# The last batch's q, k and v stores issued inside the first attention, with one LayerNorm step moved and three store waits moved to the next stage

## The chip, the cores and the metric

One core of a Trainium2 chip runs the whole program in one launch. The metric is the device time of one execution in microseconds (us); lower is better. Engines: PE (TensorE), DVE (VectorE), ACT (ScalarE), POOL (GpSimd) and SP (SyncE, which here only waits and issues DMAs).

## The reference

Input x is 8 batches of 512 tokens by 256 channels. Four residual layers follow each other; the change lies in the first.

```python
def layer_1(x):                       # heads: 16 of 16 channels, causal softmax attention
    q, k, v = split(layernorm(x) @ Wqkv.T + b)
    ctx = causal_attention(q, k, v)                    # first attention
    q2 = conv1d(ctx, conv_w, taps=3) + conv_b          # over the tokens
    ctx2 = causal_attention(q2, k, v)                  # second attention, same k and v
    return ctx2 @ out_w.T + out_b
x = x + layer_1(x)
x = x + ffn(layernorm(x))             # 8 experts, each weighted by how often the gate chose it
x = x + distance_attention(layernorm(x))
x = x + ffn(layernorm(x))
```

## The kernel before

The program is a row of stages, each a block in which every engine has its own list of instructions. A block ends with a barrier: no engine starts the next stage before all five have come to the end of their list. The stages are `project_qkv` (L252), `attention` (L687), `convolve` (L1018), `attention` again, `project_out` (L1124) and `finish_layers` with the rest. There is no scheduler; the order on each engine is the order of the code, and semaphores order the engines against each other.

**project_qkv.** For each batch b: POOL takes the inverse standard deviation (`deviation`, L186: two small operations), DVE normalises (`normalise`, L200), PE transposes the tokens (`turn`, L144), ACT and DVE split them in a high and a low part (L151, L156), PE multiplies by the weights (L410 for q and k in four units u of 6 matmuls each, L423 for v), and ACT and DVE write the parts of each unit, high (L220) and low (L225), into `qkv_out_parts`, one buffer per unit, used again by the next batch. ACT's high part of batch b waits until the stores of the same unit of batch b-1 have landed (L219). DVE adds the bias of v (L391). SP then issues nine stores for the batch: for each of four units one of 512 KB (L233) and one of 256 KB (L235), and one of 512 KB for v (L297): 3.67 MB. After batches 1 and 6 SP also loads the heads of groups 0 and 1 of the first attention (`load_early`, L549, four DMAs of 192 KB each time). At the start POOL fills constant rows of the four k buffers with eight memsets (L333) and then takes the deviation of batch 1 (L335).

**attention.** 32 groups of four heads. PE makes scores for the row maxima (L943, with the mask L936), DVE reduces them (L879, ten per group), the maxima go by way of POOL (L799) and an SP store (`store_shifts`, L748) into the q buffer as one more row, PE makes the scores anew with that row (L956), ACT takes exponentials (L853), PE multiplies by v (L985), ACT copies the result (L848) and SP stores it (`weighed`, L757). PE works two groups ahead on the maxima. SP loads groups 2 and 3 at the stage's head (L761, L763), waits for all stores of `project_qkv` (L764, L841 on ACT) and loads v (L752). The last thing on POOL is a wait for the landing of all `weighed` stores (L835, L836).

**convolve** takes batches 0 and 1 prepared by DVE inside attention. SP's list begins with loads of what the last attention groups stored (`load_rest`, L652: the sums, which DVE inverts at L665, then the contexts of batches 6 and 7 and their inverses), and only then come its stores of the results of batch 0, 1, ... (L1037). ACT's high part of batch 1 again waits for the landing of batch 0's stores. **project_out** begins in the same way (L1151), and its DVE list also begins with the inversion (L1187).

```python
def step(b, p, half, first, last):            # SP in project_qkv
    for u in range(2 * KT):
        out.store(sp, b, u)
    sp.wait_ge(s_vout, 2 * b + 2)
    sp.dma_start(sh.v[b], v[p][:, :, :]).then_inc(s_vst[p], 16)
    heads.load_early(sp, b, out)
```

## Time and profile before

| what | value |
|---|---|
| time, median of 3 runs (lowest to highest) | 1432.77 us (1431.61 to 1434.99) |
| the profiled execution's own time | 1433.18 us |
| span of its profile | 1431.6 us |
| PE busy | 1352.4 us, 94% of the span |
| DVE busy | 975.2 us, 68% |
| ACT busy | 726.6 us, 51% |
| POOL busy | 277.9 us, 19% |
| mean granted TensorE clock | 0.956 |

The span runs from the first to the last instruction on the core; the execution's own time has 1.6 us more around it. The busy shares are means over stages that have different limits, so the places where PE stands still have to be looked for one by one, in the stretches between the stages. The granted clock is 1.0 at 2.4 GHz and 0.5 at 1.2 GHz.

### The profile page before, as it was taken

How to read it: one execution, taken by the hardware profiler on the slowest of the kernel's cores; microseconds unless marked ns; L12 is line 12 of the kernel's file. 1: busy time of each engine (PE TensorE's matmuls, PEld its weight loads, DVE VectorE, ACT ScalarE, POOL GpSimd, SP SyncE). 2: the span in 40 equal slices, each digit the busy share in tenths (PEclk: the TensorE clock that was granted, in tenths of full speed). 3: DMA queues.
4: the chain of work that ended last, by engine and by line, in shares of the span. 5: the costliest groups of instructions: out<-in, count | busy, mean ns of one | idle time of the engine just before them, and what ended most of it. 6: DMA issues, size and time to landing. Idle time of an engine off the chain costs nothing. (4 is left out here: it accounts for less than half of the span.)

```text
span 1431.6 us, 32278 instructions
## 1 busy us (share of the span) xinstructions
PE 1352.4 (94%) x10628; PEld 1013.6 (71%) x10628; DVE 975.2 (68%) x1924; ACT 726.6 (51%) x1243; POOL 277.9 (19%) x563
## 2 busy tenths in 40 slices
PE   5979999999899999999988799999999999999998
PEld 4866666666577655666648778888788888878886
DVE  5857888888522788888868757676756656665555
ACT  2323777777622377777762345444444353344444
POOL 4101112322210123333332402010212221000000
PEclk9996999999999599999997799999999999999999
DMA  8993567677376356776733010000000000000000
GB/s 274 369 387 98 146 166 183 177 177 173 102 235 217 85 149 159 176 184 178 177 109 121 1 35 1 1 0 1 1 1 1 1 1 0 1 15 30 15 30 30
DMA packets 103724, 150.57 MB, mean 105 GB/s; under 512 B 44192, under 2 KB 54048, under 8 KB 103392
## 3 DMA queue, kind: packets, MB, share of 16 engines
q1 hardware_dynamic: 102752, 148.71, 36.9%
q0 software_dynamic: 896, 0.92, 0.3%
q8 instruction: 39, 0.64, 0.2%
q14 instruction: 37, 0.30, 0.1%
HBM read 85.62 MB, written 63.44 MB: 104 GB/s over the span
## 5 line engine op out<-in xcount | busy, mean ns | idle before, releaser
L879 DVE TENSOR_REDUCE block_max<-bank 128x4 f32<-128x512 f32 x640 | 408.0, 683 | 95.5 <-PE bank L936 94.7
L853 ACT ACTIVATE attn_probs<-bank 128x512 f32<-128x512 f32 x640 | 348.2, 598 | 188.6 <-PE bank L936 185.9
L1312 PE MATMUL bank<-xt_sb,expert_parts_sb 128*128 128x512 f32 (+1 forms) x1536 | 367.2, 398 | 3.9 <-POOL tail_ones L1450 2.4
L1312 PEld LDWEIGHTS bank<-xt_sb,expert_parts_sb 128*128 128x128 f32 x1536 | 287.5, 189 | 72.0 <-POOL tail_ones L1450 2.5
L943 PE MATMUL bank<-k,q 48*128 48x512 f32 (+3 forms) x1024 | 313.2, 403 | 19.5 <-PEq L277 9.3
L956 PE MATMUL bank<-q,k 49*128 49x512 f32 (+3 forms) x1024 | 301.1, 371 | 2.2 <-DMA q<-q_parts 0.8
L1322 ACT ACTIVATE spare<-bank,ffn_bias 128x512 f32<-128x512 f32 x256 | 175.5, 688 | 214.5 <-PE bank L1312 187.2
L1331 DVE SCALAR_TENSOR_TENSOR spare<-spare,ffn_share 128x512 f32<-128x512 f32 x224 | 167.1, 756 | 117.9 <-ACT spare L1322 117.3
L956 PEld LDWEIGHTS bank<-q,k 49*128 49x128 f32 x1024 | 164.8, 192 | 100.1 <-ACT attn_probs L853 89.0
L936 PE MATMUL bank<-later,pick 64*128 64x128 bf16 (+2 forms) x1280 | 203.9, 244 | 0.0
L943 PEld LDWEIGHTS bank<-k,q 48*128 48x128 f32 x1024 | 171.2, 198 | 40.1 <-DVE block_max L879 23.4
L936 PE MATMUL bank<-earlier,pick 64*128 64x128 bf16 (+2 forms) x1280 | 196.4, 237 | 0.0
L985 PE MATMUL bank<-attn_probs,attn_v 128*32 128x512 f32 (+3 forms) x2048 | 179.1, 446 | 1.1 <-issue 1.1
L799 POOL COPY shift_rows<-shift_turned 32x32 f32<-32x32 f32 x256 | 52.0, 203 | 377.2 <-DVE shift_turned L890 352.0
L936 PEld LDWEIGHTS bank<-earlier,pick 64*128 64x128 bf16 x1280 | 72.3, 97 | 23.8 <-issue 1.1
L936 PEld LDWEIGHTS bank<-later,pick 64*128 64x128 bf16 x1280 | 75.2, 100 | 15.3 <-issue 4.4
L985 PEld LDWEIGHTS bank<-attn_probs,attn_v 128*32 128x32 f32 x2048 | 47.6, 109 | 52.2 <-issue 35.0
L1530 ACT ACTIVATE spare<-spare,dist_k_norm 128x512 f32<-128x512 f32 x32 | 22.9, 717 | 107.1 <-DVE spare L1632 107.1
L1084 PE MATMUL bank<-rounded 128*128 128x512 f32 x288 | 68.9, 401 | 5.5 <-PEq L742 4.6
L1084 PEld LDWEIGHTS bank<-rounded 128*128 128x128 f32 x288 | 55.3, 192 | 19.2 <-issue 6.4
L1794 PE MATMUL bank<-spare 128*128 128x258 f32 x256 | 63.1, 389 | 2.4 <-issue 2.3
L1794 PEld LDWEIGHTS bank<-spare 128*128 128x128 f32 x256 | 46.4, 190 | 9.4 <-issue 3.9
(136 smaller groups left out, 1483.1 us busy)
## 6 DMA issues: line engine op xcount, KB each, us to landing
k<-k_parts SPq DMA_DIRECT2D x128, 192.0 KB, 3.6
q<-q_parts SPq DMA_DIRECT2D x128, 192.0 KB, 3.8
weighed<-attn_raw SPq DMA_DIRECT2D x64, 256.0 KB, 2.0
q_parts<-qkv_out_parts SPq DMA_DIRECT2D x16, 512.0 KB, 4.7
k_parts<-qkv_out_parts SPq DMA_DIRECT2D x16, 512.0 KB, 4.7
attn_v_rows<-v_rows SPq DMA_DIRECT2D x64, 128.0 KB, 3.5
spare<-weighed SPq DMA_DIRECT2D x32, 256.0 KB, 3.8
q_parts<-conv_out_parts SPq DMA_DIRECT2D x16, 512.0 KB, 2.8
```

Of the source, the lines that this page charges most:

```text
L799: pool.tensor_copy(shift_rows[r % 2][:, cut], shift_turned[r % 2][cut, :]).then_inc(s_shift_rows, 1)
L853: act.activation(probs[r % 2][:, u, :], exp_bank[exp_bank_of(r, u)][:, :], ACT.Exp, scale=SCALE).then_inc(s_exp_read, 1)
L879: dve.tensor_reduce(out, blocks, AX.X, ALU.max).then_inc(s_max_read, 1)
L936: return pe.matmul(out, sh.pick[at:at + TILE, half, :], mask, start=False, stop=last, skip_group_check=True)
L943: pe.matmul(max_bank[bank_of(u)][:, c:c + w], q[r][at:at + ROWS, h, qt * P:(qt + 1) * P], k[r][at:at + ROWS, h, 0:w], start=(c == 0), stop ...
L956: pe.matmul(exp_bank[exp_bank_of(r, u)][:, c:c + w], k[r][at:at + ROWS + 1, h, kt * P:(kt + 1) * P], q[r][at:at + ROWS + 1, h, kt * P:S], ...
L985: mm = pe.matmul(pv_bank[32 * h:32 * (h + 1), kt * P:S], v[r % 2][:, kt, h, :], probs[r % 2][:, u, c:c + S - kt * P], start=(kt == 0), sto ...
L1084: mm = pe.matmul(out.banks[u][:, :], wp[wi][:, k, at:at + P], c[p][xi][k][:, t:t + S], start=(t == 0 and i == 0 and k == 0), stop=(t == TA ...
L1312: mm = pe.matmul(self.unit_bank[u % 4][:, :], self.sh.expert_parts[wi][:, k, e, m * P:(m + 1) * P], self.sh.xt[:, xi, k, bass.ds(S * b, S) ...
L1322: act.activation(self.ring[u % len(self.ring)], self.unit_bank[u % 4][:, :], ACT.Relu, bias=self.bias[:, m, e:e + 1]).then_inc(self.s_relu, 1)
L1331: dve.scalar_tensor_tensor(out=self.acc[p][m], in0=self.ring[u % len(self.ring)], scalar=self.share[:, e:e + 1], in1=self.acc[p][m], op0=A ...
L1794: mm = pe.matmul(out_bank[j % 2][:, 0:VC], probs[:, t, j * P:(j + 1) * P], vw[p][:, t, :], start=(t == 0), stop=(t == TT - 1))
```

## The change

1. The parts of q and k and the two v buffers of `project_qkv` move from tiles of their own into `spare`, an array that lives through the attention stages and is written next by the loads of contexts from the ninth group on.
2. SP no longer issues the nine stores of batch 7 in `project_qkv`. It issues them in the first attention, after the load of group 2 and ahead of `store_shifts(0, 0)`.
3. ACT no longer waits for the stores at the head of the first attention (it does in the second). SP's wait ahead of the load of v stays.
4. POOL takes the deviation of batch 1 after two of the eight fills and the other six after it.
5. POOL's wait for the `weighed` stores at the end of each attention goes. The next stage waits instead: SP and ACT in `convolve`; SP, POOL, ACT and DVE in `project_out`, each at the head of its list. PE waits in neither.

```diff
-    def __init__(self, nc, ctx, sh, name, banks, bias, dest, units):
+    def __init__(self, nc, ctx, sh, name, banks, bias, dest, units, room=None):
...
+            n = SPLITS * S
+            self.parts = [room[:, i * n:(i + 1) * n].rearrange("p (s t) -> p s t", s=SPLITS).bitcast(F32R)
+                          for i in range(units)]
...
-        v = [sb(f"v{p}", [P, TT, D]) for p in range(2)]
+        at = 2 * KT * SPLITS * S
+        v = [spare[:, at + n * TT * D:at + (n + 1) * TT * D].rearrange("p (t d) -> p t d", t=TT) for n in range(2)]
...
+        def store(sp, b, p):
+
+            for u in range(2 * KT):
+                out.store(sp, b, u)
+            sp.wait_ge(s_vout, 2 * b + 2)
+            sp.dma_start(sh.v[b], v[p][:, :, :]).then_inc(s_vst[p], 16)
...
                 def step(b, p, half, first, last):
-                    for u in range(2 * KT):
-                        out.store(sp, b, u)
-                    sp.wait_ge(s_vout, 2 * b + 2)
-                    sp.dma_start(sh.v[b], v[p][:, :, :]).then_inc(s_vst[p], 16)
+                    if not last:
+                        store(sp, b, p)
                     heads.load_early(sp, b, out)
                 each_batch(sp, step, head=2)
                 heads.stores = out.stores() + [(s, 16 * (B // 2 + 1)) for s in s_vst]
+                heads.store_last = lambda sp: store(sp, B - 1, (B - 1) % 2)
...
-                for k in heads.k:
+                for n, k in enumerate(heads.k):
+                    if n == 1:
+                        pool.wait_ge(heads.s_ones, TILES)
+                        ln.deviation(pool, 1)
+                        pool.wait_ge(ln.s_rstd, 2)
                     for i in range(TILES):
                         pool.memset(k[i * TILE + 32:(i + 1) * TILE, :, :].bitcast(F32), 1.0).then_inc(heads.s_ones, 1)
                 pool.wait_ge(heads.s_ones, RING * TILES)
-                ln.deviation(pool, 1)
...
                 heads.load(sp, 0, 2)
+                if heads.store_last is not None:
+                    heads.store_last(sp)
                 store_shifts(0, 0)
                 heads.load(sp, 0, 3)
                 heads.wait_stores(sp)
...
                 each_group(pool, step, *BY_TURN)
-                for s, value in weighed + [(s_inverse_out, 16 * (B - 1))]:
-                    pool.wait_ge(s, value)
+                after.stores = weighed + [(s_inverse_out, 16 * (B - 1))]
...
                 act.sem_inc(s_raw, 1)
-                heads.wait_stores(act)
+                if heads.store_last is None:
+                    heads.wait_stores(act)
...
+                context.wait_stores(sp)
                 sp.dma_start(bias_sb[:, :], bias).then_inc(s_bias, 16)
...
+                context.wait_stores(sp)
                 sp.dma_start(gate_raw, gate_w.rearrange("(k p) n -> p k n", p=P)).then_inc(s_gate_w, 16)
```

Order of SP's instructions where `project_qkv` ends and the first attention begins. Before, the nine stores of batch 7 stand ahead of the stage's end, with the stage's last loads above them:

```order
L546 DMA q<-q_parts 48x1x1024 x2
L233 DMA q_parts<-qkv_out_parts 128x2x512 [waits qkv_out_lo]
L235 DMA q_parts<-qkv_out_parts 128x512
...
L297 DMA v_rows<-qkv_v 128x1024 [waits qkv_vout]
L277 UNCONDITIONAL_BRANCH
L743 UNCONDITIONAL_BRANCH [waits barrier_Pool_Activation_PE_DVE_SP_release]
L546 DMA k<-k_parts 48x1x1024 x2
L546 DMA q<-q_parts 48x1x1024 x2
L748 DMA q<-shift_rows 2x8x128 [waits attn1_shift_rows]
```

And in the changed program:

```order
L562 DMA q<-q_parts 48x1x1024 x2
L291 UNCONDITIONAL_BRANCH
L764 UNCONDITIONAL_BRANCH [waits barrier_Pool_Activation_PE_DVE_SP_release]
L562 DMA k<-k_parts 48x1x1024 x2
L562 DMA q<-q_parts 48x1x1024 x2
L238 DMA q_parts<-spare 128x2x512 [waits qkv_out_lo]
L240 DMA q_parts<-spare 128x512
...
L287 DMA v_rows<-spare 128x1024 [waits qkv_vout]
L769 DMA q<-shift_rows 2x8x128 [waits attn1_shift_rows]
```

The stores have moved past the barrier and past the loads of group 2, and stand now just ahead of the store of the first group's shifts.

POOL's instructions at the start of `project_qkv`, before:

```order
L333 MEMSET k 32x1024 [waits qkv_const]
L333 MEMSET k 32x1024 x7
L191 TENSOR_SCALAR qkv_ln_var_eps<-qkv_ln_mv 128x4 [waits qkv_ln_mean,attn1_ones,qkv_ln_tokens]
L193 TENSOR_TENSOR qkv_ln_rstd<-qkv_ln_var_eps,minus_half 128x4 [waits qkv_ln_var]
L191 TENSOR_SCALAR qkv_ln_var_eps<-qkv_ln_mv 128x4 [waits qkv_ln_tokens,qkv_ln_mean]
```

And in the changed program:

```order
L350 MEMSET k 32x1024 [waits qkv_const]
L350 MEMSET k 32x1024
L191 TENSOR_SCALAR qkv_ln_var_eps<-qkv_ln_mv 128x4 [waits qkv_ln_mean,attn1_ones,qkv_ln_tokens]
L193 TENSOR_TENSOR qkv_ln_rstd<-qkv_ln_var_eps,minus_half 128x4 [waits qkv_ln_var]
L350 MEMSET k 32x1024 [waits qkv_ln_rstd]
L350 MEMSET k 32x1024 x5
L191 TENSOR_SCALAR qkv_ln_var_eps<-qkv_ln_mv 128x4 [waits qkv_ln_mean,attn1_ones,qkv_ln_tokens]
```

The deviation of batch 1 (the first L191 and L193) now has two fills ahead of it; six fills stand between it and the deviation of batch 2.

## Rows read from the trace of the kernel before

**Rows 1.** The page's head and its busy time by engine.
```profile
span 1431.6 us, 32278 instructions
PE 1352.4 (94%) x10628; PEld 1013.6 (71%) x10628; DVE 975.2 (68%) x1924; ACT 726.6 (51%) x1243; POOL 277.9 (19%) x563
```

**Rows 2.** Windows: stretch, length, busy of PE, PEld, DVE, ACT, POOL; clock, DMA share, GB/s.
```profile
21.50:33.00 11.50, 9.24 (x50) 8.37 (x51) 9.54 (x26) 2.55 (x4) 2.05 (x3) 0.77 0.67 246
33.00:60.00 27.00, 27.00 (x167) 24.00 (x166) 21.93 (x59) 11.15 (x18) 3.14 (x6) 1.00 1.01 353
60.00:96.00 36.00, 35.59 (x212) 30.90 (x211) 27.11 (x66) 13.21 (x21) 3.19 (x5) 1.00 1.04 399
```

**Rows 3.** Timeline from 12 us: start, length, engine, line, tiles, idle before and releaser.
```profile
12.80 7.94 POOL L333 MEMSET k<- 32x1024 f32 x8
14.45 0.37 DVE L184 BATCH_NORM_AGGREGATE qkv_ln_mv<-qkv_ln_stats 128x2 f32<-128x6 f32 x4
21.24 1.05 POOL L193 TENSOR_TENSOR qkv_ln_rstd<-qkv_ln_var_eps,minus_half 128x4 f32<-128x4 f32 x1
23.76 1.97 PE L144 MATMUL bank<-ident,qkv_ln_tokens 128*128 128x128 f32 x8 [5.97 <-DVE qkv_ln_tokens L200]
```

**Rows 4.** DMA issues of the load of batches 2 to 7: count, size, us to landing.
```profile
x_res<-x SPq DMA_DIRECT2D x1, 3072.0 KB, 17.6
```

**Rows 5.** Timeline of ACT and DVE at the end of project_qkv and of DVE after it.
```profile
96.78 0.69 ACT L220 ACTIVATE qkv_out_parts<-bank,qkv_bias_qk 128x512 fp32r<-128x512 f32 x1 [1.31 <-DMA k_parts<-qkv_out_parts]
98.17 1.41 DVE L391 TENSOR_TENSOR qkv_v<-bank,qkv_bias_v 128x256 f32<-128x256 f32 x4
105.81 0.11 DVE L893 MEMSET block_max<- 128x64 f32 x1 [6.23 <-PEq L277]
```

**Rows 6.** Timeline of SP over the same stretch and the head of the first attention.
```profile
96.66 0.58 SPq L233 DMA_DIRECT2D q_parts<-qkv_out_parts  x1
...
104.37 0.95 SPq L297 DMA_DIRECT2D v_rows<-qkv_v  x1
...
107.58 1.22 SPq L546 DMA_DIRECT2D q<-q_parts  x2
116.30 0.67 SPq L748 DMA_DIRECT2D q<-shift_rows  x1
```

**Rows 7.** Timeline of PE: the first matmul that reads the shifts.
```profile
121.25 0.77 PE L956 MATMUL bank<-q,k 49*128 49x512 f32 x1
```

**Rows 8.** Windows of the entries of both attentions, and the gap ahead of the second.
```profile
105.80:136.00 30.20, 28.46 (x179) 20.34 (x180) 22.97 (x43) 7.76 (x13) 4.50 (x24) 0.50 0.43 114
462.00:464.00 2.00, 0.00 (x0) 0.00 (x0) 0.66 (x1) 0.00 (x0) 0.00 (x0) 0.91 0.98 378
464.00:497.80 33.80, 31.62 (x202) 22.05 (x205) 25.05 (x46) 9.55 (x16) 5.87 (x26) 0.50 0.45 105
```

**Rows 9.** One line: POOL's waits for the stores at both attentions' ends (min/median/max ns).
```profile
L836 POOLq EVENT_SEMAPHORE  x2: 7744/7849/7954, 381.7 to 742.4; - x2
```

**Rows 10.** Timelines of SP, PE and ACT at the entry of convolve.
```profile
391.15 0.34 SPq L1032 DMA_DIRECT2D conv_bias<-conv_b  x1
...
402.23 0.46 SPq L235 DMA_DIRECT2D q_parts<-conv_out_parts  x1
391.34 18.51 PE L1084 MATMUL bank<-rounded 128*128 128x512 f32 x72 [4.61 <-PEq L742]
410.74 1.65 PE L1084 MATMUL bank<-rounded 128*128 128x512 f32 x6 [0.88 <-DVE rounded L683]
407.94 0.69 ACT L220 ACTIVATE conv_out_parts<-bank,conv_bias 128x512 fp32r<-128x512 f32 x1 [5.75 <-DMA q_parts<-conv_out_parts]
```

**Rows 11.** Windows of convolve's first stretch.
```profile
391.00:410.00 19.00, 18.51 (x72) 14.66 (x72) 3.40 (x6) 3.20 (x6) 5.17 (x4) 0.91 0.68 198
```

**Rows 12.** Timeline of PE and DVE at the entry of project_out, and a window behind it.
```profile
752.19 8.25 PE L1225 MATMUL bank<-rounded 128*128 128x256 f32 x48 [4.63 <-PEq L742]
756.03 0.55 DVE L665 RECIPROCAL last_sums<-last_sums 128x64 f32<-128x64 f32 x1 [14.19 <-DMA last_sums<-weighed]
760.00:780.00 20.00, 14.89 (x104) 14.43 (x103) 19.18 (x49) 4.32 (x8) 7.45 (x8) 0.86 0.46 160
```

More of the change, by code:

```diff
@@ L211, in __init__ @@
         self.banks, self.bias, self.dest, self.units = banks, bias, dest, units
-        self.parts = [sb(f"parts{i}", [P, SPLITS, S], F32R) for i in range(units)]
+        if room is None:
+            self.parts = [sb(f"parts{i}", [P, SPLITS, S], F32R)[:, :, :] for i in range(units)]
+        else:
+            n = SPLITS * S
+            self.parts = [room[:, i * n:(i + 1) * n].rearrange("p (s t) -> p s t", s=SPLITS).bitcast(F32R)
+                          for i in range(units)]
         self.s_made, self.s_hi, self.s_lo = sem("made"), sem("hi"), sem("lo")
@@ L249, in split_weights, with project_qkv @@
         dve.tensor_tensor(lo, raw, hi.bitcast(F32), ALU.subtract).then_inc(s_lo, 1)
-def project_qkv(nc, sh, x, w, b_qk, b_v, heads, conv_w, out_w, rounded):
+def project_qkv(nc, sh, x, w, b_qk, b_v, heads, conv_w, out_w, rounded, spare):
     with ExitStack() as ctx:
@@ L270, in project_qkv @@
         out = SplitOut(nc, ctx, sh, "qkv_out", sh.psum[2:6], bias_qk,
-                       [(sh.q_parts, 0), (sh.q_parts, 1), (sh.k_parts, 0), (sh.k_parts, 1)], 2 * KT)
+                       [(sh.q_parts, 0), (sh.q_parts, 1), (sh.k_parts, 0), (sh.k_parts, 1)], 2 * KT, spare)
         vbank = sh.psum[6:8]
@@ L523, in __init__ @@
         self.s_ones = sh.semaphore(f"{name}_ones")
-        self.stores = []
+        self.stores, self.store_last = [], None
     def wait_stores(self, eng):
@@ L650, in load_inverse, with wait_stores @@
         eng.dma_start((to or self.inverse)[k], rows.unsqueeze(0).broadcast_to([HD, H // KT, S])).then_inc(self.s_in[k], 16)
+    def wait_stores(self, eng):
+        for s, value in self.stores:
+            eng.wait_ge(s, value)
     def load_rest(self, sp):
@@ L1048, in _ @@
             def _(act):
+                context.wait_stores(act)
                 act.wait_ge(s_bias, 16)
@@ L1155, in _ @@
             def _(pool):
+                context.wait_stores(pool)
                 for b in range(B):
@@ L1168, in _ @@
             def _(act):
+                context.wait_stores(act)
                 split_weights(act, None, gate_raw, gate_high, None, s_gate_w, 16, s_whi, None, 0)
@@ L1186, in _ @@
             def _(dve):
+                context.wait_stores(dve)
                 context.invert_last(dve)
@@ L1844, in hybrid_layer @@
             heads = HeadLoads(sh, "attn1", loads, sh.q_parts, sh.k_parts)
-            project_qkv(nc, sh, x, w_qkv, b_qk, b_v, heads, conv_w, out_w, rounded)
+            project_qkv(nc, sh, x, w_qkv, b_qk, b_v, heads, conv_w, out_w, rounded, spare)
             attention(nc, sh, "attn1", heads, context)
```

## The prediction

> **What bounds the kernel now.** I read the page first: PE is busy 94% of the span [rows 1], so over most stages only PE's own work counts and the change, which touches no matmul, can win only where PE stands still. So I went next to the windows and timelines of those places; the edits touch four of them.
>
> (a) At the start PE stands still for 5.97 us until the tokens of batch 1 come [rows 3]. DVE has the moments of that batch at 14.45 + 0.37 = 14.82 us, but POOL is in its eight fills until 12.80 + 7.94 = 20.74 and ends the deviation at 22.29 only.
>
> (b) From 33 us on the DMA engines are full: a share of 1.01 to 60 us and 1.04 to 96 us, at 399 GB/s [rows 2]. The same windows show PE busy all along, which misleads: ACT's last high part waits for the store of the batch before [rows 5], so the rate at which stores drain sets the end. Batch 7's last results are in DVE's hands at 98.17 + 1.41 = 99.58. Then all engines wait for SP, which issues stores until 104.37 + 0.95 = 105.32 [rows 6]; the next stage starts at 105.81 [rows 5], 0.49 us later, and that is what the barrier costs when SP is last.
>
> (c) Where convolve begins, PE waited 4.61 us at the barrier and starts at 391.34 [rows 10]. POOL's wait for the stores ended at 381.7 + 7.74 to 7.95, so 389.4 to 389.7 [rows 9], and SP's first issue is at 391.15: here the barrier costs 1.5 us behind the landing. But PE stands still once more, 0.88 us ahead of 410.74, for work of DVE that follows ACT's high part of batch 1 at 407.94, which waited 5.75 us for a store of batch 0 that SP issued at 402.23 [rows 10]. The chain that decides is SP's, not PE's.
>
> (d) At project_out it is DVE that decides: it starts with the inversion of the sums at 756.03 and is busy 19.18 of the 20 us from 760 [rows 12].
>
> **The change, part by part.**
>
> *Deviation amid the fills.* Two fills of 7.94/8 = 0.99 us end at 14.78, so the deviation can start at DVE's 14.82 and ends about 1.5 us later, at 16.3, where it ended at 22.29. The normalised tokens come at about 17.8, and PE, which ends its first two units there (23.76 - 5.97 = 17.79), goes on without the gap: PE gains 5.97 us, and about 1 us more because its clock stays up. What passes to the end of the stage is the idle time of the DMA engines alone. The large load of x lands at about 3.6 + 17.6 = 21.2 us [rows 4], and ahead of that the queue is full in either version. From 21.5 to 33 the share is 0.67 against 1.03 when full [rows 2]: 11.5 x (1 - 0.67/1.03) = 4.0 us idle. Smaller holes up to about 44 us are an estimate of 0.8. With stores of batch 0 ready at about 18.6 and DVE able to take batch 2's moments at 21.2, I find no hole left: **-4.8 us**. Ends: nothing (the load of x holds everything) and the 6.9 us of PE. I take the DMA value, since the later windows are full. The six fills now end at about 22.3, ahead of the deviation of batch 2 (DVE's moments for it come at about 23): they cost nothing; without that cover they would cost what is left of 5.9 us.
>
> *Stores behind the barrier.* The stage now ends with DVE at 99.58, not with SP at 105.32: **-5.7 us**. SP's nine stores, 96.66 to 105.32, now follow the loads of group 2. What is queued behind them is the store of the shifts, needed by PE at 121.25 [rows 7] and issued at 116.30 [rows 6]. In times of before shifted by the 10.5 us won, its data are ready at 105.8. The DMA work itself is only reordered: before, it was through at about 111, so with 4.8 us less idle time now at about 106. SP issues some microseconds ahead of the engines, since the queue holds what it issued, and is back at its wait in time. If it is late it is by 1.3 us (95.3 + 3.1 for loads + 8.7 for stores = 107.1), and PE's use was 4.3 us after the issue end of before: cover enough for issue plus a landing of 2 to 3 us. Bounds: 0 and 2 us lost; I take 0. The loads of group 2 stand ahead of the stores and are needed no earlier than the shifts. ACT's wait is gone at no cost; it had nothing to do before 122 us.
>
> *Clock at the entry.* PE idle time ahead of the first attention shrinks from 9.3 us to about 3.5. Ahead of the second attention 2.9 us of it were enough for the clock to fall (0.91 in 462 to 464, then 0.50) [rows 8], so I expect the entry at 1.2 GHz again. It lasted 30.2 us in the first attention and 33.8 in the second at nearly the same work [rows 8]; before had the shorter one, and now either can come. 3.6 us more at half clock on a busy PE cost 1.8 at most; half of that is **+0.9 us** (bounds 0 and 1.8). The Trainium skill ("TensorE: Matmul & The Clock Gate", Part 1) says that the number of slow matmuls at a start varies from run to run and advises not to fit a model to it. By that rule both clock terms of this sum fall away and it ends 2.6 us lower; the two rows just compared agree that it varies, but not that it can be left out of a sum of this size.
>
> *Wait in convolve.* PE can start at 388.3 instead of 391.34, but the 72 matmuls of batches 0 and 1 take 18.51 us with 3.4 of them at half clock [rows 10, 11], so 16.8 at full clock, to 405, where it waits for DVE's part of batch 2. SP starts at the landing, 389.6, not 391.15, and with it the whole chain to 410.74 shifts: -1.5. PE now idles over 4 us ahead of batch 2 where it idled 0.88. The gap of 4.61 at the entry brought 3.4 us of half clock (19 x (1 - 0.91) x 2) [rows 11], worth 1.7 us, and this time nothing hides it: +1.7. Together **+0.2 us** (bounds -1.5 and +1.7).
>
> *Wait in project_out.* SP's list shifts by the same 1.5 us, DVE's inversion with it, and DVE is the bound behind it: **-1.5 us** (bounds 0 and -2.0). PE's earlier start, 3 us, is lost waiting for DVE.
>
> The parts in another array, the removed ACT wait and the longer lists cost nothing that I can see.
>
> **Sum.** -4.8 - 5.7 + 0.9 + 0.2 - 1.5 = -10.9 us. The profiled execution took 1433.18, so 1422.3; the median before is 0.4 lower, so **1421.9 us**.
>
> **The rivals.**
>
> 1. *The start's gain stays at the start.* If the load of x or the DMA engines let nothing be pulled ahead, the first term is zero: -6.1, 1426.7 us. For it: DMA is the bound of the stage. Against: 4 us of idle DMA just where stores become ready sooner. 0.14.
>
> 2. *The first attention is entered at full clock.* PE's idle time is then too short for the clock to fall. The stretch of 30.2 us has DVE busy 22.97 [rows 8], so it cannot shrink by more than 7.2; with the 0.9 taken back: -19.0, 1413.8 us. Against: the second attention's entry. 0.12.
>
> 3. *Convolve's second wait leaves the clock alone.* Then 1.7 more is won: 1420.2 us. 0.10. Against: every PE gap of 2.9 us or more that I read was followed by half clock.
>
> 4. *Slower: the first attention stays at half clock.* Its entry runs at 1.2 GHz and must fill PE enough to be let up again; the moved entry may miss that for long. Each microsecond of it on a PE that is busy costs up to 0.5. To use up 10.9 us it takes some 22 us more than the 30.2, so an entry of over 52 us; at 60 us the time is 1421.9 - 0.9 + 29.8 / 2 = 1435.9. For it only that the entry's length varies; both entries read are within 3.6 us of each other. 0.02.
>
> 5. *The barrier opens no sooner*, since another engine's list ends late, ACT's or POOL's. Then the 5.7 and both 1.5s are gone: 1421.9 + 8.7 = 1430.6 us. The rows show both idle there. 0.02.
>
> **How the numbers follow.** The forecast has 0.60, on its own from 1419 to 1425 by the bounds of the clock and of the two waits. The range has to hold rivals 1 and 3 as well: 1416 to 1427 leaves out rivals 2, 4 and 5 and the tails. A measurement of this kernel can tell 0.2%, 2.9 us, from no change; only rivals 4 and 5 come near that: faster 0.96, same 0.02, slower 0.02.
>
> **What would show it.** Right: POOL's second L193 at about 15.3 and PE's second transpose at about 17.9; a DMA share near 1.03 from 21.5 us; the attention's first DVE memset near 95.3, PE there at clock 0.50; the shift store near 106; PE's second start in convolve near 399 (410.74 - 10.5 + 0.9 - 1.5), after a gap of over 4 us and followed by a dip of the clock; DVE's inversion in project_out some 10 to 12 us ahead of its 756.03. Wrong: an attention that starts later than 97 (first two terms), a PE wait on the shifts (the cover), clock 1.00 in the entry (rival 2), or a chain in convolve that starts no sooner behind the store's landing.

## The result and the profile after

The changed kernel takes 1424.64 us (median of 4 runs, 1423.32 to 1425.15) against 1433.88 in the runs of before beside it (4 runs, 1431.61 to 1435.39): a ratio of 0.9927, 95% interval 0.9899 to 0.9955. Run a second time as it is (x11 below) it takes 1422.46, ratio 0.9909 (0.9876 to 0.9942). So it is faster by about 0.8%. The forecast was 1421.9.

The profiled execution took 1425.15 us; the page's head and engines:

```profile
span 1423.6 us, 32280 instructions
PE 1358.0 (95%) x10628; PEld 1017.2 (71%) x10628; DVE 977.4 (69%) x1924; ACT 728.4 (51%) x1243; POOL 278.3 (20%) x563
```

PE has the same 10628 matmuls as before and is busy 5.6 us longer [rows 1], as more of its work runs at half clock (below). Where the 8.0 us between the profiled executions lie can be read by following one event of each stage in both traces (us from the start of the span):

| event | before | after | lead of after |
|---|---|---|---|
| DVE's last sum of v, end of project_qkv | 99.58 | 95.86 | 3.7 |
| DVE's first memset in attention 1 | 105.81 | 96.24 | 9.6 |
| last probability-times-v matmul of attention 1 ends | 386.74 | 379.60 | 7.1 |
| PE's second start in convolve | 410.74 | 402.87 | 7.9 |
| first instruction of attention 2 | 464.07 | 458.59 | 5.5 |
| last such matmul of attention 2 ends | 747.56 | 741.84 | 5.7 |
| DVE's inversion in project_out | 756.03 | 748.07 | 8.0 |
| first expert matmul | 825.45 | 816.91 | 8.5 |
| end of span | 1431.6 | 1423.6 | 8.0 |

A difference between neighbouring leads is what a stretch gave or took: the start gives 3.7, the barrier 5.9, attention 1 takes back 2.4, convolve 1.7, attention 2 nothing, project_out gives 2.8, the tail takes 0.5.

The start, timeline of POOL, DVE and PE (compare [rows 3]):

```profile
12.95 1.95 POOL L350 MEMSET k<- 32x1024 f32 x2
15.52 1.05 POOL L193 TENSOR_TENSOR qkv_ln_rstd<-qkv_ln_var_eps,minus_half 128x4 f32<-128x4 f32 x1
16.63 6.11 POOL L350 MEMSET k<- 32x1024 f32 x6
16.60 4.24 DVE L200 TENSOR_SCALAR qkv_ln_tokens<-x_res,qkv_ln_mv,qkv_ln_rstd 128x256 f32<-128x256 f32 x4 [1.65 <-POOL qkv_ln_rstd L193]
20.90 1.10 PE L144 MATMUL bank<-ident,qkv_ln_tokens 128*128 128x128 f32 x8 [1.99 <-DVE qkv_ln_tokens L200]
```

The deviation ends at 16.57, close to the 16.3 forecast, but the four normalise instructions behind it take 4.24 us, and PE, expected at 17.9, starts on batch 1 at 20.90. The same line over the whole stage (count, then min/median/max ns):

```profile
L200 DVE TENSOR_SCALAR qkv_ln_tokens<-x_res,qkv_ln_mv,qkv_ln_rstd x12: 404/412/1121, 8.5 to 27.7; 128x256 f32<-128x256 f32 x12
```

A median of 412 ns and a maximum of 1121: only the ones that run beside POOL's fills are slow. At the other end of the stage, timeline of DVE, SP and PE (compare [rows 5 to 7]):

```profile
94.45 1.41 DVE L407 TENSOR_TENSOR spare<-bank,qkv_bias_v 128x256 f32<-128x256 f32 x4
96.24 0.11 DVE L916 MEMSET block_max<- 128x64 f32 x1 [0.38 <-PEq L291]
105.77 1.13 SPq L287 DMA_DIRECT2D v_rows<-spare  x1
106.94 0.70 SPq L769 DMA_DIRECT2D q<-shift_rows  x1
111.67 0.77 PE L979 MATMUL bank<-q,k 49*128 49x512 f32 x1
```

DVE's idle time at the barrier is 0.38 us where it was 6.23; SP issues the last store of v only at 105.77, in the attention, with the shifts' store right behind it, and no releaser stands behind PE's first matmul that reads the shifts: it is 9.58 us earlier than before, like the whole stage. Windows of attention 1's entry and of the stretch behind it (clock is the last column but two):

```profile
96.24:133.60 37.36, 35.69 (x250) 25.04 (x250) 26.97 (x49) 11.71 (x20) 4.51 (x24) 0.53 0.60 174
134.00:137.00 3.00, 2.82 (x32) 1.42 (x30) 2.69 (x6) 1.90 (x4) 1.21 (x5) 1.00 0.68 205
```

A clock of 0.53 over 37.36 us is (1 - 0.53) x 2 x 37.36 = 35 us at 1.2 GHz; before it was 30.2 [rows 8]. Convolve and project_out (compare [rows 10, 12]):

```profile
382.38 0.35 SPq L1056 DMA_DIRECT2D conv_bias<-conv_b  x1
393.89 0.46 SPq L240 DMA_DIRECT2D q_parts<-conv_out_parts  x1
381.25 16.96 PE L1109 MATMUL bank<-rounded 128*128 128x512 f32 x72 [1.65 <-PEq L763]
402.87 17.48 PE L1109 MATMUL bank<-rounded 128*128 128x512 f32 x64 [4.65 <-DVE rounded L704]
400.06 0.69 ACT L225 ACTIVATE conv_out_parts<-bank,conv_bias 128x512 fp32r<-128x512 f32 x1 [9.52 <-DMA q_parts<-conv_out_parts]
748.07 0.55 DVE L686 RECIPROCAL last_sums<-last_sums 128x64 f32<-128x64 f32 x1 [11.96 <-DMA last_sums<-weighed]
748.57 1.27 DVE L1228 TENSOR_TENSOR x_res<-bank,x_res 128x512 f32<-128x512 f32 x2
```

PE's idle time at convolve's entry fell from 4.61 to 1.65 us and its first 72 matmuls take 16.96 us, all at full clock. But ahead of batch 2 it now stands still 4.65 us where it stood 0.88, and behind that the clock falls; windows:

```profile
402.90:407.50 4.60, 4.60 (x11) 3.63 (x12) 0.51 (x1) 0.00 (x0) 0.00 (x0) 0.50 1.09 373
407.50:410.00 2.50, 2.50 (x11) 1.99 (x11) 0.00 (x0) 0.21 (x1) 0.00 (x0) 0.89 1.01 169
```

### The profile page after: what moved, and what is told of

It reads as the page before. It is cut to its first block and busy times, and to the rows that moved or that the text cites. A ratio compares the mean times of both kernels' runs of the same rounds, so it can differ in the third digit from the quotient of the medians.

```text
span 1423.6 us, 32280 instructions
## 1 busy us (share of the span) xinstructions
PE 1358.0 (95%) x10628; PEld 1017.2 (71%) x10628; DVE 977.4 (69%) x1924; ACT 728.4 (51%) x1243; POOL 278.3 (20%) x563
## 5 line engine op out<-in xcount | busy, mean ns | idle before, releaser
L1008 PEld LDWEIGHTS bank<-attn_probs,attn_v 128*32 128x32 f32 x2048 | 47.9, 109 | 52.8 <-issue 35.7
L151 ACT CAST xt_sb<-bank 128x512 fp32r<-128x512 f32 (+1 forms) x48 | 26.6, 602 | 53.6 <-PE bank L144 53.6
```

Source lines behind the costliest of these rows:

```text
L1008: mm = pe.matmul(pv_bank[32 * h:32 * (h + 1), kt * P:S], v[r % 2][:, kt, h, :], probs[r % 2][:, u, c:c + S - kt * P], start=(kt == 0), sto ...
```

## The experiments

Theory T: the forecast's terms, with one correction, that the fills beside DVE's normalise cost what is missing at the start. Rivals for the single terms stand in the expectations. Each run has executions of the kernel before beside it, and its ratio is against those. "Starts" means DVE's first instruction of attention 1; "stage" is from there to the end of the attention's last matmul.

**x1: the deviation of batch 1 back behind all eight fills**, the rest of the change kept.

```diff
-                for n, k in enumerate(heads.k):
-                    if n == 1:
-                        pool.wait_ge(heads.s_ones, TILES)
-                        ln.deviation(pool, 1)
-                        pool.wait_ge(ln.s_rstd, 2)
+                for k in heads.k:
...
+                ln.deviation(pool, 1)
```

> The changed kernel with the deviation of batch 1 behind all eight fills again (part 4 undone). My account: what the earlier deviation won at the attention's start is the idle time of the DMA engines, 3.7 us in the trace of the change (DVE's last sum of batch 7 ends at 95.86 against 99.58), so the attention's first DVE memset moves from 96.24 to about 100.0 and the time rises by 3.7, give or take 2 us for the clock. Rival, the start's gain is hidden by the DMA-bound stage: the memset stays near 96.2 and the time within 1 us. DVE's normalising of batch 1 should take 0.41 us an instruction again, not 1.12, if it is the fills beside it that slow it.

Measured: 1428.26 us (6 runs, 1425.86 to 1430.17), ratio 0.9952 (0.9935 to 0.9968). Attention 1 starts at 100.39, 4.15 us later than with the change and 2.8 to 3.0 later than in x4, x5, x9 and x11, which have the same start as the change. All twelve of L200 are short again:

```profile
L200 DVE TENSOR_SCALAR qkv_ln_tokens<-x_res,qkv_ln_mv,qkv_ln_rstd x12: 404/409/444, 8.4 to 31.4; 128x256 f32<-128x256 f32 x12
```

So the early deviation's gain does pass to the end of the stage; rival 1 falls.

**x2: the deviation early, and the six fills in pieces that stand behind DVE's normalise**, so that no fill runs beside it.

```diff
+                def fill(rings):
+                    for n in rings:
...
+                    pool.wait_ge(heads.s_ones, TILES * (n + 1))
+                fill((0,))
+                ln.deviation(pool, 1)
...
+                    if isinstance(b, int) and b < 2:
+                        pool.wait_ge(ln.s_tokens, TT * (b + 2))
+                        fill((1,) if b == 0 else (2, 3))
```

> The changed kernel with the other six fills placed so that none runs beside DVE's normalising: two behind the normalising of batch 1, four behind that of batch 2. My account: the four normalising instructions of batch 1 fall from 1.12 to 0.41 us, PE gets its tokens 2.8 us sooner, the DMA hole near 21 to 24 us closes, and the attention starts near 95.1, 1.1 us sooner than in the change (the 4.8 us of the prediction). Rival: the load of x, which lands near 21, holds the stage, the instructions are fast but the attention starts at 96.2 as before. A third: the late fills delay the deviation of batch 2 or 3 and the attention starts later.

Measured: 1420.89 us (4 runs, 1418.77 to 1421.12), ratio 0.9908 (0.9887 to 0.9930). By its ratio this is not told apart from the change (0.9927, and 0.9909 in x11); the evidence is in the trace. Timeline of DVE, POOL and PE in x2:

```profile
16.57 1.38 DVE L200 TENSOR_SCALAR qkv_ln_tokens<-x_res,qkv_ln_mv,qkv_ln_rstd 128x256 f32<-128x256 f32 x4 [1.64 <-POOL qkv_ln_rstd L193]
18.02 1.94 POOL L347 MEMSET k<- 32x1024 f32 x2 [1.48 <-DVE qkv_ln_tokens L200]
18.67 1.47 PE L144 MATMUL bank<-ident,qkv_ln_tokens 128*128 128x128 f32 x8
```

The same four instructions take 1.38 us instead of 4.24, PE has no gap ahead of batch 1, and attention 1 starts at 94.47, 1.8 to 3.1 us sooner than where the fills run beside the normalise (96.24 to 97.55). The DMA hole is gone; one window of the change, and the same of x2:

```profile
21.50:33.00 11.50, 11.50 (x70) 10.12 (x69) 10.17 (x26) 5.14 (x9) 2.45 (x4) 1.00 0.97 360
```

```profile
21.50:33.00 11.50, 11.50 (x72) 10.22 (x71) 10.22 (x32) 4.83 (x8) 5.06 (x6) 1.00 1.04 397
```

**x3: the last batch's stores back ahead of the barrier.**

```diff
-                    if not last:
-                        store(sp, b, p)
+                    store(sp, b, p)
...
-                heads.store_last = lambda sp: store(sp, B - 1, (B - 1) % 2)
```

> The changed kernel with batch 7's nine stores in project_qkv again, ahead of the barrier (part 2 undone; ACT waits for the stores again). My account: the attention starts when SP has issued them, 5.3 to 5.9 us later than 96.24, near 102, and the time rises by about 5.7, give or take 2 us for the clock. Rival: the barrier then falls together with DMA backlog in such a way that what was won early is lost on the shifts' store anyway: the first matmul that reads the shifts stays within 2 us of 111.67.

Measured: 1429.46 us (10 runs, 1425.68 to 1435.3), ratio 0.9968 (0.9949 to 0.9986). DVE in x3, timeline:

```profile
95.76 1.41 DVE L405 TENSOR_TENSOR spare<-bank,qkv_bias_v 128x256 f32<-128x256 f32 x4
103.41 0.11 DVE L914 MEMSET block_max<- 128x64 f32 x1 [6.24 <-PEq L291]
```

The wait of 6.24 us is back, and the attention starts at 103.41, where x4 and x5, whose DVE ended at the same 97.17 and 97.18, start at 97.55: the stores' move is worth 5.86 us there. (103.41 is later than the 102 expected because DVE ended 1.3 us later than in the change's first profile.)

**x4: POOL's waits for the stores back at the ends of the attentions** (they are in convolve and project_out in the change).

```diff
-                after.stores = weighed + [(s_inverse_out, 16 * (B - 1))]
+                for s, value in weighed + [(s_inverse_out, 16 * (B - 1))]:
+                    pool.wait_ge(s, value)
+                after.stores = []
```

> The changed kernel with POOL's wait for the stores at the end of both attentions and none in the stages behind (part 5 undone). My account: in convolve the wait moved to SP won 0.7 to 1.5 us on the chain that ends at PE's second start and lost 2.6 to the clock, so undoing it is worth 1 to 2 us less time there; in project_out it won 2.2 us, which are lost: in sum between -1 and +2 us. Rival, PE's start is what counts: both attentions' ends cost 3 us each again, +6 us. To be seen: PE idle ahead of batch 2 in convolve about 1 us or less instead of 4.65, and clock 1.00 behind it.

Measured: 1426.64 us (10 runs, 1421.69 to 1430.42), ratio 0.9949 (0.9930 to 0.9968). From attention 1's end to attention 2's start it takes 77.8 us. The change's code takes 79.0, 79.1 and 78.9 there in three profiles (the change, x1, x3) and 77.4 and 76.9 in two (x2, x11), so the moved wait changes this stretch by between -0.9 and +1.3 us: nothing, on the whole. From attention 2's end to the first expert matmul it is 77.9 (before: 77.9) against 75.1: there it wins 2.8. What DVE waits for in project_out is seen in its second sum of batch 0, timelines of before and of x4:

```profile
757.54 0.69 DVE L1199 TENSOR_TENSOR x_res<-bank,x_res 128x512 f32<-128x512 f32 x1 [0.33 <-PE bank L1225]
```

```profile
749.23 0.69 DVE L1230 TENSOR_TENSOR x_res<-bank,x_res 128x512 f32<-128x512 f32 x1 [1.12 <-PE bank L1256]
```

PE in x4 at convolve's entry, timeline:

```profile
383.19 18.51 PE L1111 MATMUL bank<-rounded 128*128 128x512 f32 x72 [4.64 <-PEq L763]
403.03 9.27 PE L1111 MATMUL bank<-rounded 128*128 128x512 f32 x39 [1.33 <-DVE rounded L704]
```

One long gap either way: at the barrier, or ahead of batch 2.

**x5: convolve's own stores of batch 0 ahead of the four loads and stores that wait for the landing**, everything else as in the change.

```diff
-                context.load_rest(sp)
+                context.load_rest(sp, lambda: [out.store(sp, 0, u) for u in range(KT)])
...
-                    for u in range(KT):
+                    for u in range(0 if is_first(b) else KT):
```

> The changed kernel with convolve's stores of batch 0 issued by SP between the store of the inverted sums and the wait for its landing, instead of behind all of the loads of batches 6 and 7. My account: PE's earlier start in convolve was lost because ACT's high part of batch 1 waits for these stores, which SP issues last. Then the gap of 4.65 us ahead of batch 2 shrinks to under 1, the half clock behind it goes, and the stretch from the last PV matmul of the first attention to the start of the second falls from 79.0 us (3 profiles) to 71.5 to 74. Rival, the loads themselves hold convolve (their landing or POOL's products): the gap moves to a later batch and the stretch stays above 77.

Measured: 1417.68 us (4 runs, 1414.45 to 1419.71), ratio 0.9892 (0.9856 to 0.9927). SP, ACT and PE in x5, timeline:

```profile
387.60 0.40 SPq L238 DMA_DIRECT2D q_parts<-conv_out_parts  x1
392.62 0.72 SPq L660 DMA_DIRECT2D spare<-weighed  x1
394.46 0.69 ACT L225 ACTIVATE conv_out_parts<-bank,conv_bias 128x512 fp32r<-128x512 f32 x1 [3.60 <-PE bank L1111]
381.58 30.63 PE L1111 MATMUL bank<-rounded 128*128 128x512 f32 x131 [1.66 <-PEq L765]
```

ACT's high part waits for PE now and no longer for a store, PE runs past batch 2 without a gap, and the clock doesn't fall. The way from attention to attention is 71.7 us, 7.3 less than in the change's first profile and 5.2 less than in its second (x11), where the dip is shorter. The intervals of the ratios overlap (0.9899 to 0.9955 for the change); the stretch is the stronger evidence.

**x6: x2's fills and x5's order together.**

> Both: fills apart (run before: attention starts at 94.5, 1420.9 us) and convolve's stores of batch 0 first. My account: the two gains add, 1420.9 less 5 to 7: 1414 to 1416 us. Rival: convolve's gain is not there, about 1421.

Measured: 1415.06 us (4 runs, 1414.23 to 1420.49), ratio 0.9881 (0.9841 to 0.9921); attention 1 starts at 94.14, convolve's way is 71.7 again. A second set of runs of the same kernel:

> x6 once more on the chip of these runs: 1415 us, 9 to 10 below the change; the stretch between the attentions 71.7 us again.

gave 1415.9 (4 runs, 1414.27 to 1423.95), ratio 0.9871 (0.9824 to 0.9918), with convolve's way at 71.7; it is 6.6 us below the change beside it (x11), not the 9 to 10 expected.

**x7: x2's fills and matmuls that compute nothing needed**, to keep PE busy over the barriers and through the light work of the entries: 16 behind project_qkv, 12 behind convolve, one behind each unit of the attentions' first part.

```diff
+    def keep_busy(self, pe, bank, count):
...
+        for _ in range(count):
+            pe.matmul(out, self.pick[:, 0, :], self.later[:, :].unsqueeze(1).broadcast_to([P, 4, P]), start=True,
+                      stop=True, skip_group_check=True)
```

> Fills apart, and PE kept busy with matmuls whose result nobody reads: 16 behind project_qkv's last (3.4 us), 12 behind convolve's last (2.6 us), and one of 512 columns behind each of the 20 units of row maxima that open each attention. My account: the half clock at the entries (30.7 to 37.5 us in the profiles) costs time because PE is busy in all of it; at 2.4 GHz the stretch from the attention's first DVE memset to its last PV matmul, 281 to 283.5 us, falls by 5 to 8 us in each attention, since DVE, busy 23 of the 30 us, is the next bound. Rival, the entry is bound by DVE's 20 maxima of 0.68 us and the chain over POOL and SP: then 0 to 2 us less, or more time where the added matmuls hold PE. Third: the clock falls all the same.

Measured: 1445.04 us (6 runs, 1442.46 to 1450.69), ratio 1.0070 (1.0036 to 1.0104). Windows of x7 ahead of the attention and of its entry:

```profile
92.00:96.00 4.00, 3.40 (x18) 1.53 (x16) 2.71 (x10) 0.00 (x0) 0.99 (x2) 0.98 0.63 143
96.00:124.00 28.00, 28.00 (x82) 12.16 (x82) 12.97 (x21) 0.00 (x0) 1.11 (x12) 0.50 0.60 182
```

The clock is full until 96 and then at 1.2 GHz, although PE's busy time is 3.40 of the 4 us ahead and all of the 28 behind. The attention takes 298.2 us against 281.4 in x2. Of the three accounts in the expectation the third, that the clock falls all the same, is the one seen: filling the gap did not hold the clock, and the filler matmuls themselves, at half clock, lengthen the entry.

**x8: x6 with the same filler matmuls.**

> Fills apart, convolve's stores of batch 0 first, and PE kept busy at both entries. My account: 1415 less 10 to 16, so 1399 to 1405 us. If the entries are bound by DVE's chain: 1411 to 1415.

Its ten runs spread from 1412.33 to 1441.45 us (median 1436.1), nine of them above both ranges of the expectation; with such a spread it settles nothing. The fastest had a mean clock of 0.982, against 0.957 to 0.971 in the other nine, and was not the profiled one, so what the fillers did to the clock there is open.

**x9: x5 with POOL's waits back (x4's edit)**, to price the moved wait once SP's chain is mended.

> The changed kernel with convolve's stores of batch 0 first AND POOL's waits for the stores at the end of both attentions back (none in the stages behind): against x5, only part 5 is undone. My account: with SP's chain out of the way PE's start is what counts in convolve, so there the moved wait is now worth the 3 us by which PE starts sooner, and perhaps 1.7 more for the half clock that follows the longer gap: the stretch from the last PV matmul to the second attention 71.7 in x5, 74.5 to 76.5 here; project_out 2.8 us slower as well, so 1417.7 + 6 to 8. Rival, the wait's place is worth nothing in convolve whatever SP does: that stretch stays at 71.7 to 72.5.

Measured: 1422.96 us (4 runs, 1419.63 to 1424.71), ratio 0.9894 (0.9853 to 0.9934). Attention to attention takes 76.2 us against x5's 71.7, and from attention 2 to the experts 77.7 against 73.8 (and 73.6 to 75.4 in other profiles of that code). PE and one window of x9:

```profile
383.20 29.17 PE L1113 MATMUL bank<-rounded 128*128 128x512 f32 x118 [4.61 <-PEq L765]
383.00:390.00 7.00, 6.80 (x23) 5.45 (x24) 0.57 (x2) 0.69 (x1) 1.10 (x1) 0.76 0.61 161
```

The wait of 4.61 us brings (1 - 0.76) x 2 x 7 = 3.4 us of half clock, worth 1.7 us; with the 2.95 us of longer idle time that is 4.6, the 4.5 found. The time is 5.3 us above x5's, a little less than the 6 to 8 expected. So the moved wait, worth nothing in convolve by x4's comparison, is worth 4.5 us once the stores are in the better order.

**x10: x6, and in project_out DVE's work in another order**: the gate's split behind the sums of batch 0, and the inversion behind the first moments, since DVE waits there for the last sums' load while PE's results lie ready.

```diff
-                context.invert_last(dve)
-                split_weights(None, dve, gate_raw, gate_high, gate_low, s_gate_w, 16, s_whi, s_wlo, 1)
-                dve.wait_ge(s_const, 16)
...
+                    if first:
+                        split_weights(None, dve, gate_raw, gate_high, gate_low, s_gate_w, 16, s_whi, s_wlo, 1)
+                        dve.wait_ge(s_const, 16)
...
+                    if first:
+                        context.invert_last(dve)
```

> x6 with DVE's list in project_out in another order: the sums of batch 0 and their moments first, the inversion that waits for SP's load behind them. My account: DVE is the bound behind the entry and idles there until the load lands (748.1 in the change, PE's results of batch 0 are there at 746.6), so the stretch from the second attention's last PV matmul to the first expert matmul falls from 75.0 by 1 to 3 us. Rival: the later inversion holds the loads of batches 6 and 7 and nothing or less than nothing is won.

Measured: 1412.95 us (4 runs, 1410.14 to 1415.65), ratio 0.9833 (0.9792 to 0.9874). DVE in x10, timeline:

```profile
735.88 0.69 DVE L1229 TENSOR_TENSOR x_res<-bank,x_res 128x512 f32<-128x512 f32 x1 [9.25 <-PE bank L1260]
...
740.09 0.52 DVE L690 RECIPROCAL last_sums<-last_sums 128x64 f32<-128x64 f32 x1
```

From attention 2's end to the experts it takes 71.4 us, against 75.0 and 75.4 in the two profiles of x6. Not all of this is the order's. DVE's last sum of the stage starts 56.4 us after attention 2's end, against 58.1 and 58.6, so 1.7 to 2.2 us are won by then; the rest comes behind it, where PE is at half clock for less long. Windows of the 35 us that follow the first 40, in x6 and in x10:

```profile
770.70:805.70 35.00, 28.20 (x179) 26.99 (x177) 24.46 (x71) 8.91 (x17) 15.18 (x18) 0.70 0.00 1
```

```profile
772.40:807.40 35.00, 25.32 (x170) 23.33 (x170) 26.02 (x83) 7.76 (x15) 13.80 (x16) 0.82 0.08 22
```

x5 and x11, without this edit, also have less half clock there than x6 and take 73.8 and 73.6. By the medians x10 is 3 us ahead of x6's second set (x12), where the intervals overlap. It is the fastest version of the study: 21.9 us below the kernel before and 9.5 below the change (x11), side by side.

**x11: the change itself, once more**, to see what of the ledger repeats.

> The changed kernel itself once more, on the chip of these runs: 1424 to 1426 us; attention starting at 96.2 to 97.6, and half clock at the first entry for 30.7, 34.1 or 37.5 us.

Measured: 1422.46 us (5 runs, 1418.17 to 1424.94), below the 1424 to 1426 expected. Its profiled span is 1416.6, 7 us shorter than the first. At the start the two read alike but for the clock; PE's gap and the windows of x11:

```profile
20.80 1.09 PE L144 MATMUL bank<-ident,qkv_ln_tokens 128*128 128x128 f32 x8 [2.07 <-DVE qkv_ln_tokens L200]
20.00:24.00 4.00, 3.20 (x14) 2.75 (x15) 3.94 (x8) 1.07 (x2) 2.54 (x3) 0.74 0.87 320
97.40:128.00 30.60, 28.93 (x182) 20.68 (x182) 22.95 (x43) 7.83 (x14) 4.50 (x24) 0.50 0.69 204
128.20:131.00 2.80, 2.80 (x47) 1.91 (x42) 2.21 (x4) 1.91 (x5) 0.00 (x0) 1.00 0.47 63
```

Here the 2.07 us in which PE waits for the slowed normalise are followed by a clock of 0.74 (it was 1.00 behind the 1.99 us of the first profile), and DVE ends the stage at 97.02, 1.2 later. And here attention 1 is back at full clock after 30.6 us, not 35.

The ledger of this second profile adds up to 15.0 us, where the first had 8.0: the start gives 2.6, the barrier 5.9, attention 1 nothing, convolve 0.4, attention 2 gives 1.8, project_out 4.3, the tail 0.1. Only the barrier's entry repeats within 0.1 us. The profiled execution was the fastest of its five, 4.3 us below their median.

## Why the prediction was right, and where it was not

The forecast was 2.7 us below the first median and 0.6 below the second. The direction and the places were right; two steps failed (that the fills cost nothing, and that in project_out PE's earlier start is lost) and other sizes were off, in both directions. That the time came this close is in part luck, since the errors of the terms cancel.

**The deviation amid the fills.** Forecast -4.8; measured -3.7 in the change's first profile and -2.4 to -2.6 in the five others with this start (x3, x4, x5, x9, x11: DVE ends at 97.02 to 97.18). The step that failed is "they cost nothing", said of the six fills. They were weighed as a delay of POOL's next deviation only. They cost something on another engine: L200 takes 1.12 us beside them and 0.41 otherwise. PE comes to batch 1 3.0 us later than forecast: 2.0 us of that is this wait, and the other 1.0 is its own first twelve matmuls, which took 5.49 us where before had 4.50. The DMA share between 20 and 24 us is 0.83 instead of 1.05 in x2, and in five of six profiles PE's gap of 2.0 to 2.2 us was followed by a lower clock besides. One sign that the prediction named for being wrong, an attention that starts later than 97, did appear: it starts at 97.40 in x11 and at 97.55 in x4, x5 and x9. x2 puts a number on it: with the fills apart DVE ends at 94.09 (93.3 to 94.1 with x6, x10 and x12), a gain of 5.5 to 6.2 us. The DMA hole of 4.8 was thus read somewhat too small, within its bound of 6.9.

The trace of the kernel before already had the effect, beside another instruction of POOL's, in the third layer. Timelines of POOL and DVE in before:

```profile
1090.90 2.42 POOL L1480 TENSOR_TENSOR x_res<-x_res,spare 128x1024 f32 x1
1091.63 2.82 DVE L200 TENSOR_SCALAR spare<-x_res,dist_ln_mv,dist_ln_rstd 128x256 f32 x4
```

Four normalises take 2.82 us there instead of 1.38. The first of them ends at 1093.47, 0.15 us after POOL's addition, and in the change each of the four slow ones ends 0.14 to 0.15 us after a fill ends. Not every DVE instruction is slowed: the BN statistics keep their 0.41 us, and L230 takes 0.73 beside the fills and 0.74 in x1, where they are over. One normalise ends per fill (4.24 / 4 = 1.06 us; 6.11 / 6 = 1.02 us), while a fill grows by 0.03 only. The Trainium skill ("SBUF — State Buffer", SBUF: two separate sides) says that GpSimd and a VectorE operation in a 2-port mode exclude each other from a shared port pair for a whole instruction; and the Trainium skill ("VectorE: DVE Perf Modes", What auto-detection actually checks) has an operation take such a mode, where firmware enables it, if its single source and its destination are in SBUF and their sizes are even or equal. By that rule L200 waits for the fill that is running, and L230, which reads PSUM, doesn't: the trace agrees in this, but the fills' own 1.02 us do not show the 0.4 us that each would in turn have to wait. The BN statistics, from SBUF to SBUF too, are not slowed, so it is not shown what singles the normalise out.

**Stores behind the barrier.** Forecast -5.7, measured 99.58 to 105.81 against 95.86 to 96.24, which is -5.85, and -5.86 in x3. The barrier costs 0.38 us. The cover for the shifts held.

**Clock at the entry.** Forecast +0.9 with bounds 0 and 1.8; measured +2.4, outside them. The mechanism is right and the size of the variation was taken from two rows only. Counting in each trace the microseconds at half clock from attention 1's start, and the length of the stage (x7 and x8, whose attention has more matmuls, left out):

| kernels | half clock, us | stage, us |
|---|---|---|
| before, x2, x3, x4, x6, x9, x11 | 30.1 to 31.0 | 280.9 to 282.1 |
| x5, x12 | 33.3 and 33.4 | 282.4 and 282.7 |
| after, x1, x10 | 35.3 to 35.7 | 283.4 to 283.6 |

Both the change and its repetition stand in this table, five microseconds apart, so it takes no change of the code to get from one row to another; half the difference in half clock is the difference in time. The two kernels with the stores ahead of the barrier (before, x3) are both in the first row, and so are five of the other ten: too few profiles to tell whether the change makes the long entry more frequent. Rival 2 (entry at full clock) did not come in these profiles, and x7 shows that its filler matmuls do not bring it either. Rival 4 (an entry of over 52 us) did not come.

**Wait in convolve.** Forecast +0.2, measured +1.7, at its upper bound. The chain was read right: SP's issues behind the landing decide, PE starts at 381.25, is stopped before batch 2 for 4.65 us, and the clock falls behind it. Reckoned from attention 1's end, PE's second start comes 0.7 us sooner than before where 1.5 was forecast (ACT's high part now waits 9.52 us for the store), and from there to attention 2 it takes 2.4 us more where 1.7 was forecast, the half clock having lasted 6.8 us and not 3.4. In x2 and x11, where it lasted 3.4, the two are 1.5 and 2.0 sooner and 1.6 more, as forecast. So the term is right for one length of the dip and 1.5 too low for the other. Rival 3 (a gap without a dip) fell: each of the six profiles with a gap of 3.4 us or more there has a dip. x5 shows the chain by mending it.

**Wait in project_out.** Forecast -1.5, bounds 0 and -2.0; measured -2.8, -2.5 to -2.9 in x1, x2, x3, x6 and x12, and -4.2 and -4.3 in x5 and x11. The step that failed is that DVE, started by SP's load, is the bound and "PE's earlier start, 3 us, is lost waiting for DVE". In before DVE's second sum waits 0.33 us for PE's result, and in x4 1.12: there the inversion comes 0.8 us sooner after attention 2's end than before (7.7 against 8.5), yet the stage takes the same 77.9. So with the wait on POOL it was PE that decided. With the wait moved PE starts 3 us sooner, the inversion 2.3, and the two sums of batch 0 stand back to back (1.27 us); DVE's last sum of the stage starts 3.0 us sooner than before. The inversion came 8.0 us ahead of its 756.03, not the 10 to 12 named. The further 1.4 us of x5 and x11 come behind that last sum, in profiles with 27.3 us at half clock in the stage against 37.5, so they are not the moved wait's. x10 shows that behind the change DVE's wait for the load has become the bound: taking the two sums during it wins another 1.7 to 2.2 us by the last sum.

**Rivals 1 and 5.** x1 and x3 each gave back what their part is worth, so both fall. The errors of the terms partly cancel: against the ledger of the first profile the sum missed 1.1, 1.5 and 1.5 us (start, clock, convolve) one way and 1.3 the other (project_out), and 0.1 in the rest: 2.9 us, the difference between the 10.9 forecast and the 8.0 found there. Against x11's ledger of 15.0 the same sum is 4.1 too small. The medians lie between the two, 9.2 and 12.4 us below before.

PE's first twelve matmuls (the first two units of project_qkv, from 13.3 us) took 4.5 to 5.5 us, and this is no effect of the early deviation: the traces have the clock rise to full at 16.5 or 16.6 us in before, x1, x8 and x10, where they took 4.50 to 4.58, and at 17.4 in x7 (4.90) and 18.2 to 19.6 in the others (5.26 to 5.49).

Left open: what makes the half-clock stretches of the entries and of project_out long or short in the same code. Not tried: x10 with the attentions' entries changed in another way than by filler matmuls.

## What to carry to other kernels

A moved instruction must be costed against every engine whose instructions now run beside it, not only against its own queue: look in the trace of before for the same instruction at its slowest, and at what ran beside it. Here that would have shown the normalise at 2.82 us for four instead of 1.38. When a wait is moved off one engine, look at the order of the queue that then decides: here the wait moved into convolve won nothing as it was, and was worth 4.5 us once batch 0's own stores stood ahead of those that wait for the landing. When two engines arrive close to each other, as PE and DVE did in project_out, ask of both what the next one waits for before calling one of them the bound. And where a clock dip's length varies by itself by some microseconds, read it in more than one profile before giving it bounds.

## What had not been expected of the hardware

- A VectorE tensor_scalar of 128x256 f32 from SBUF to SBUF takes 1.12 us beside a run of GpSimd memsets of 32x1024 f32 and 0.41 us without them (x2: 1.38 us for four, against 4.24); in before, beside a GpSimd addition of 128x1024 f32, four take 2.82 us.
- The half-clock stretch at attention 1's entry comes in steps for the same work: about 30 to 31, 33.4 and 35.5 us in twelve profiles; the same code showed both 30.3 and 35.3.
- With PE busy in 3.40 of 4.00 us and then in 28.00 of 28.00, the granted clock still went from 0.98 to 0.50 (x7).
- A PE gap of 2.0 to 2.2 us at 19 to 21 us was followed by a granted clock of 0.70 to 0.77 from 20 to 24 us in five profiles and by 1.00 in one.
- The barrier costs 0.38 us when DVE is the last to arrive.
